# Two adaLN transformer layers on one core: token halves staggered across the stage boundaries

## The diff under test

1. A norm is now made of two parts, one for each half of the tokens (`NormPart`), whose steps are called one by one from the stages around them. The root is taken on VectorE with integer operations and three Newton steps; the activation `Sqrt` is gone.
2. Output projection of attention 0: half 0 is done within the last attention unit, half 1 in a block of its own, beside the norm of half 0.
3. Expert stages: the norm of half 1 is finished in them, beside the first `up` products of half 0. In the first and last units the halves are taken one after the other (`up_index`, `down_index`). The tail of experts 0 holds the norm of half 0 of the next stage. Router 0 is turned ahead of unit 1 and router 1 after unit 5 (before: after units 1 and 4). For 8 groups the choice uses `max` and `match_replace` in place of comparisons of all pairs, and the scores are copied by ScalarE.
4. Attention 1 holds the norm of half 1 at its start and of half 0 of the next stage in its last value products. The weights of experts 1 are loaded in it, and their eight slots lie in the buffers of the queries and keys (`hold`); eight units are split ahead, once the last scores are done, where four were.
5. GpSimd waits for the router's choice before it splits further units.
6. The store is part of experts 1, in four pieces.

The core of the diff:

```diff
+    def invert(self, dve):
+        nc, order = self.nc, self.order(dve)
+        order.done += 9
+        bits, guess = self.var[:].bitcast(I32), self.r0[:].bitcast(I32)
+        order.link(nc.vector.tensor_scalar(guess, bits, 1, None, ALU.arith_shift_right))
+        order.link(nc.vector.tensor_scalar(guess, guess, -1.0, RSQRT_GUESS, ALU.mult, ALU.add))
+        for step in range(RSQRT_STEPS):
+            root = self.r0 if step % 2 == 0 else self.rstd
+            better = self.rstd if step % 2 == 0 else self.r0
+            order.link(nc.vector.scalar_tensor_tensor(self.r1[:], root[:], -0.5, root[:], ALU.mult, ALU.mult))
+            order.link(nc.vector.tensor_tensor(self.r1[:], self.r1[:], self.var[:], ALU.mult))
+            order.link(nc.vector.scalar_tensor_tensor(better[:], self.r1[:], 1.5, root[:], ALU.add, ALU.mult))
+        nc.vector.scalar_tensor_tensor(self.nmr[:], self.mv[:, :, 0], -1.0, self.rstd[:], ALU.mult, ALU.mult)\
+            .then_inc(self.rstd_ready, 1)
...
 # first_norm (norm 0a), VectorE
+            for part in parts:
+                part.stats(dve)
+                part.invert(dve)
+            for part in parts:
+                part.scale_dve(dve)
+            mod.columns(dve, chip.ps[:, BANKS - 1, 0:6 * NC], mod.mm_done)
...
 # attention0_heads, TensorE
+                    if u == UNITS - 1 and kt == OUT_TURN:
+                        pe.wait_ge(max_free, m_place["turn", u - 1][0] + 1)
+                        ao.turn(pe, 0, T_BANKS)
+                    if u == UNITS - 1 and kt == OUT_PRODUCTS:
+                        ao.products(pe, 0, M_BANKS)
                     values(u * STEPS + kt - LAG)
+            ao.done(pe, 0)
+            norm.turn_in(pe)
             for step in range(UNITS * STEPS - LAG, UNITS * STEPS):
                 values(step)
             turn(UNITS - 1)
...
 # attention0_output, TensorE and VectorE
+            ao.turn(pe, 1, T_BANKS)
+            ao.products(pe, 1, M_BANKS)
+            parts[0].turn_back(pe)
+            ao.done(pe, 1)
+            parts[1].turn_in(pe)
...
+            parts[0].invert(dve)
+            ao.keep_lo(dve, 1, T_BANKS)
+            parts[0].scale_dve(dve)
+            ao.residual(dve, 1, M_BANKS)
+            parts[0].finish_scale(dve)
+            parts[1].stats(dve)
+            parts[0].finish_low(dve)
...
 # Router.choose
+        if G == 8:
+            for j in range(NJ):
+                order.mark(nc.vector.max(best[:, j, :], gsum[:, j, :]))
+            order.settle()
+            order.link(nc.vector.memset(best[:, :, top_groups:8], -BIG))
+            for j in range(NJ):
+                order.mark(nc.vector.match_replace(gmask[:, j, :], best[:, j, :], gsum[:, j, :], -BIG))
+            order.settle()
+            order.link(ts(gfill[:], gmask[:], -BIG, -BIG, ALU.not_equal, ALU.mult))
+            order.link(tt(m4, b, fill, ALU.add))
...
 # experts, GpSimd
+            pool.wait_ge(router.cw_ready, 1)
+            for k in range(exp.early, STATIC):
                 exp.split_unit(pool, order, k, 0, k)
...
 # experts, TensorE
+            for e in range(NP):
+                up(e, 0)
+            if gated:
+                begun.turn_back(pe)
+                router.logits(pe, 0)
+                begun.done(pe)
+                router.logits(pe, 1)
+                down(0, 0)
+                router.turn_scores(pe)
+                up(0, 1)
+                mod.products(pe, router.BANK + 1)
+                down(0, 1)
+                pe.wait_ge(mod.kept, 1)
+                router.turn(pe)
+            else:
+                router.logits(pe, 0)
+                begun.turn_back(pe)
+                down(0, 0)
+                begun.done(pe)
+                router.logits(pe, 1)
+                up(0, 1)
+                router.turn_scores(pe)
...
+            if TU:
+                first, second = n_units - 2, n_units - 1
+                up(first, 0)
+                down(first - LAG, 0)
+                up(second, 0)
+                down(first - LAG, 1)
+                for d in range(n_units - TD, n_units):
+                    down(d, 0)
+                up(first, 1)
+                pe.wait_ge(added, NC)
+                next_parts[0].turn_in(pe)
+                down(n_units - TD, 1)
+                up(second, 1)
+                for d in range(n_units - TD + 1, n_units):
+                    down(d, 1)
+                next_parts[0].turn_back(pe)
+                pe.wait_ge(added, 2 * NC)
+                next_parts[1].turn_in(pe)
+            else:
...
+                turn_out(pe, 0)
+                down(n_units - 1, 1)
+                turn_out(pe, 1)
...
 # attention1, TensorE: start, and end of the last layer
+            fold(0, SECOND)
             project(K_FIRST)
+            pe.wait_ge(vo_lo_done, 2)
             project(Q_FIRST)
-            pe.wait_ge(vo_lo_done, 2)
+            before.turn_back(pe)
             project_v(0)
+            before.done(pe)
...
+                if last_layer:
+                    values(1, 0, 0, NJ // 2)
+                    pe.wait_ge(o_lo, LAST * OB + 1 + NC)
+                    after[0].turn_in(pe)
+                    values(1, 0, NJ // 2, NJ)
+                    values(1, 1, 0, NJ // 2)
+                    after[0].turn_back(pe)
+                    values(1, 1, NJ // 2, NJ)
+                    pe.wait_ge(o_lo, LAST * OB + 1 + OB)
+                    after[1].turn_in(pe)
...
+        @block.gpsimd
+        def _(pool):
+            router.split(pool)
+            pool.wait_ge(s_mm, LAST * NJ + NJ)
+            exp.split(pool)
```

More of the change, by code:

```diff
@@ L193, in _, with __init__ @@
                                           chip.ps[:, half * NC + c, :])
[L196 to L218, removed]
+class NormTiles:
+    def __init__(self, chip, ctx, name, xn=None, hf=None):
+        n = f"ln{name}_"
+        self.xn = chip.sb(n + "xn", [P, 4, D], ctx=ctx) if xn is None else xn
+        self.hf = chip.sb(n + "hf", [P, NC, HALF], ctx=ctx) if hf is None else hf
+        self.shared = hf is not None
+        self.st = chip.sb(n + "st", [P, 4, 6], ctx=ctx)
+        self.mv = chip.sb(n + "mv", [P, 4, 2], ctx=ctx)
+        self.small = [chip.sb(n + s, [P, 4], ctx=ctx) for s in ("var", "r0", "r1", "rs", "nm")]
@@ L220, in _, with first_norm @@
+def first_norm(nc, chip, parts, beside, mod):
+    block_of = nc.Block()
+    with block_of as block:
         @block.gpsimd
         def _(pool):
-            for weights in beside:
-                weights.split(pool)
+            beside.split(pool)
         @block.tensor
         def _(pe):
[L227 to L247, removed]
+            for part in parts:
+                part.turn_in(pe)
@@ L248, in _ @@
+            mod.products(pe, BANKS - 1)
+            pe.wait_ge(mod.ready, 1)
+            for part in parts:
+                part.turn_back(pe)
             chip.keep_busy(0, 3)
@@ L251, in _ @@
         def _(dve):
[L252 to L261, removed]
@@ L299, in _ @@
[L299 to L316, removed]
+            mod.activate(act)
@@ new lines, in attention0_output, with _ @@
+def attention0_output(nc, chip, ao, parts, beside, exp, T_BANKS, M_BANKS):
+    with nc.Block() as block:
+        @block.sync
+        def _(sp):
+            for weights in beside:
+                weights.load(sp)
+            exp.load(sp)
+            exp.load_rest(sp)
+        @block.gpsimd
+        def _(pool):
+            for weights in beside:
+                weights.split(pool)
+            exp.split(pool)
+        @block.tensor
+        def _(pe):
+            ao.turn(pe, 1, T_BANKS)
[3 more added lines that the diff above has]
+            parts[1].turn_in(pe)
@@ L1091, in __init__, with add_slots, up_index, down_index @@
         self.w_split, self.down_mm, self.order_sem = (chip.sem(n + s) for s in ("ws", "dm", "po"))
+    def add_slots(self, n, ctx):
+        for i in range(len(self.w_hi), min(n, self.slots)):
+            self.w_hi.append(self.chip.sb(f"{self.name}wh{i}", [P, self.wall], F32R, ctx))
+            self.w_lo.append(self.chip.sb(f"{self.name}wl{i}", [P, self.wall], F32R, ctx))
+    def up_index(self, e, half):
+        NP, first = self.n_plain, self.n_units - self.tail_ups
+        if e < NP:
+            return half * NP + e
+        if e >= first:
+            return 2 * first + half * self.tail_ups + e - first
+        return 2 * e + half
+    def down_index(self, d, half):
+        NP, first = self.n_plain, self.n_units - self.tail_downs
+        if d < NP:
+            return half * NP + d
+        if d >= first:
+            return 2 * first + half * self.tail_downs + d - first
+        return 2 * d + half
     def place(self, i, pos, ring, back=0):
@@ L1121, in load, with load_rest @@
     def load(self, sp):
-        for e in range(self.early + self.RAWS):
+        for e in range(self.RAWS):
+            self.load_unit(sp, e, 0, e)
+    def load_rest(self, sp):
+        for e in range(self.RAWS, self.early + self.RAWS):
```

(155 more changed lines are left out.)

746 lines of the change are left out of this document (448 added, 298 removed).

## The computation

```python
x = L0_attn_X                                    # (1, 1024, 256)
mod = (_silu(L0_c) @ L0_wmod).reshape(1, 6, 1, -1)
sa, ca, ga, sb, cb, gb = (mod[:, i] for i in range(6))
ga = (2 * (ga >= 0) - 1) * jnp.maximum(jnp.abs(ga), 0.25)      # gb likewise
h = _layernorm(x) * (1 + ca) + sa
x = x + ga * _L0_attn_ref(h, ...)    # 32 query heads, 8 key heads of 8, then @ Wo
h = _layernorm(x) * (1 + cb) + sb
x = x + gb * _L0_ffn_ref(h, ...)     # 16 experts, best 2 of 4 groups, best 4; silu(g) * u; plus a shared expert
# layer 1: the same frame, with
#   _L1_attn_ref: four attentions in a row, one head of 256, q = x @ Wq[i] + bq[i] and so on
#   _L1_ffn_ref:  64 experts of 64, best 4 of 8 groups, best 6; relu(.)**2; plus a shared one
```

## Where the time went without the edit

| | |
|---|---|
| time, median of 3 | 1157.38 us (1157.35 to 1161.06) |
| profiled execution | 1155.84 us, span 1154.0 us |
| mean granted TensorE clock | 0.976 of full speed |
| busy TensorE / VectorE / ScalarE / GpSimd | 1066.9 / 808.5 / 606.9 / 212.6 us |
| DMA | 50.73 MB, mean 44 GB/s |

### One profiled run, no edit

One profiled execution on the slowest core, in us unless ns is written; L12 is line 12 of the kernel. 1 busy time (PEld: TensorE's weight loads), 2 busy tenths in 40 slices (PEclk: granted clock), 3 DMA queues, 4 the chain that ended last, 5 costly groups with the idle time before them and its releaser, 6 DMA issues. The chain is left out here.

```text
span 1154.0 us, 15343 instructions
## 1 busy us (share of the span) xinstructions
PE 1066.9 (92%) x5508; PEld 711.7 (62%) x5508; DVE 808.5 (70%) x1155; ACT 606.9 (53%) x837; POOL 212.6 (18%) x164
## 2 busy tenths in 40 slices
PE   7889898999999998799999799999999978999997
PEld 6443333333333333487888588888888856788885
DVE  7588888888888881657666666474737566777766
ACT  3336777777777777422222454353535245666663
POOL 4200101101011000234544000000000035644430
PEclk8879999999999999889999999999999999999999
DMA  4000000000000000304331100000000022854541
GB/s 139 0 1 1 1 1 1 1 1 1 1 1 1 1 1 1 111 24 153 118 118 60 27 11 19 1 18 0 0 0 1 1 60 69 205 145 137 141 127 59
DMA packets 27624, 50.73 MB, mean 44 GB/s; under 512 B 7184, under 2 KB 14096, under 8 KB 27568
## 3 DMA queue, kind: packets, MB, share of 16 engines
q1 hardware_dynamic: 27568, 49.99, 14.7%
HBM read 48.61 MB, written 1.38 MB: 43 GB/s over the span
## 5 line engine op out<-in xcount | busy, mean ns | idle before, releaser
L801 DVE TENSOR_REDUCE ac_mxp<-ps 128x2 f32<-128x1024 f32 (+1 forms) x337 | 311.1, 963 | 56.3 <-PE ps L617 56.2
L776 ACT ACTIVATE ac_p<-ps 128x1024 f32<-128x1024 f32 x256 | 248.0, 1024 | 69.7 <-PE ps L628 66.4
L617 PE MATMUL ps<-a_kk,ac_qa 64*128 64x512 f32 x512 | 163.9, 477 | 35.7 <-DVE ac_mxp L801 31.1
L617 PEld LDWEIGHTS ps<-a_kk,ac_qa 64*128 64x128 f32 x512 | 68.9, 188 | 150.1 <-DVE ac_mxp L801 120.5
L1282 ACT ACTIVATE e_a<-ps 128x512 f32<-128x512 f32 x102 | 61.1, 599 | 155.4 <-PE ps L325 154.6
L628 PE MATMUL ps<-ac_qb,a_kk 64*128 64x512 f32 x512 | 136.7, 437 | 3.2 <-ACT ac_p L776 1.6
L642 PE MATMUL ps<-ac_p,a_vall 128*32 128x512 f32 x1024 | 136.8, 608 | 0.1
L1196 DVE TENSOR_TENSOR e_hl<-e_hf,e_hh 128x512 fp32r<-128x512 f32 x96 | 99.2, 1073 | 40.1 <-ACT e_hh L1301 39.4
L325 PE MATMUL ps<-h_hi,e_wh 128*128 128x512 f32 x272 | 108.6, 399 | 0.0
L325 PE MATMUL ps<-h_lo,e_wh 128*128 128x512 f32 x272 | 107.9, 397 | 0.0
L325 PE MATMUL ps<-h_hi,e_wl 128*128 128x512 f32 x272 | 106.9, 393 | 0.0
(11 more groups left out here) (270 smaller groups left out, 1797.6 us busy)
## 6 DMA issues: line engine op xcount, KB each, us to landing
e_cwb<-e_cwd SPq DMA_DIRECT2D x64, 256.0 KB, 3.8
e_raw<-in_experts SPq DMA_DIRECT2D x34, 256.0 KB, 2.6
e_cwb<-e_cwd SPq DMA_DIRECT2D x16, 512.0 KB
e_raw<-in_experts SPq DMA_DIRECT2D x17, 384.0 KB, 3.1
mo_w<-in_wmod SPq DMA_DIRECT2D x2, 1536.0 KB, 8.6
x_tok<-in_x SPq DMA_DIRECT2D x2, 512.0 KB, 4.6
out_x<-s_o SPq DMA_DIRECT2D x2, 512.0 KB, 3.2
ap_rk<-in_rep_k SPq DMA_DIRECT2D x1, 512.0 KB, 8.3
```

The lines of the kernel that those rows point to most:

```text
L617: last = nc.tensor.matmul(ps[:, bank + i, :], qa[rows, u % 2, j * P:(j + 1) * P], kk[g % 2][rows, h, half * HALF:(half + 1) * HALF], start ...
L776: nc.scalar.activation(probs[:, step % SLOTS, pair::2, :], ps[:, bank:bank + 2, :], ACT.Exp, scale=SCALE).then_inc(score_free, 1)
L801: nc.vector.tensor_reduce(flat[:, p:p + size], ps[:, bank:bank + size, :], AX.X, ALU.max)\
```

## Measured

Run time went down by 0.69%.

The kernel after took 1149.78 us (median of 7 runs, 1147.83 to 1152.41) against 1157.35 us before (7 runs, 1154.68 to 1161.06): ratio 0.9931, interval 0.9913 to 0.9949. It is 7.6 us faster; 28 us were forecast. The profiled execution took 1149.81 us, its span is 1148.0 us (before: 1155.84 and 1154.0).

A forecast was written before the change was run, and what follows sets the result against it. TensorE was taken as almost always busy inside long stages, losing time only at three boundaries and both ends. Savings of 10 + 9 + 8 + 2.5 - 1.5 = 28 us gave about 1130 us, range 1117 to 1145.

The forecast's parts named there:

- first norm: Start of the kernel: the norm inverts twice in thirteen small steps; 1.5 us lost.
- first boundary: Attention 0's output projection to the first router product, 28.3 us before: half 0's projection and both norms overlapped, net 10 us off.
- second boundary: End of experts 0 into attention 1, 16 us before: expert tail hides half 0's norm, projections run beside half 1's; net 9 us.
- third boundary: End of attention 1 to the router's start at 942.7 us, 17 us before: half 0 hidden in last value products; net 8 us.
- store: End of the kernel: one barrier fewer, half 0 sent early, four copies of 2.5 us shrink to one on the path; 2.5 us.
- thirteen small steps: The norm at the kernel's start, which now inverts twice: these steps were to cost 1.5 us.
- 18 us off the chain: Between attention 0 and experts 0: credit for a shorter chain, before charges of 3 and 5 us left net 10 us.
- 3 us for the last attention unit: Last unit of attention 0: charge for crowding it with half 0's output projection, 3 us.
- 5 us for the choice of experts: Start of experts 0: charge because the choice, formerly under four units of expert products, has too few under it; 5 us.
- waits of about 3 us in the tail: Tail of experts 0: its last units, pushed together by halves, should wait some 3 us, leaving net 9 us.
- run of identity matmuls of 3.6 us: Between experts 0 and attention 1: TensorE's 10.1 us there included 3.6 us of unread identity products and a second such run.

## Looking back

### Why the direction was right and the size wrong

Forecast were 28 us in five terms. The two traces show 6.0 us between their ends, and the timed medians 7.6 us. Term by term, from the traces:

| term | forecast, us | found, us |
|---|---|---|
| first norm, done in two halves | −1.5 | −6.2 |
| first boundary, with the crowded last attention unit | +10 | +1.5 |
| second boundary, with the tail of experts 0 | +9 | +5.9 |
| layers of attention 1 | 0 | −1.1 |
| third boundary, with the tail of attention 1 | +8 | +8.1 |
| stage of experts 1 behind its first weighed product | 0 | −4.5 |
| store | +2.5 | +2.4 |
| sum | 28 | 6.0 |

(The terms found are rounded one by one; unrounded they add up to 6.00.)

**The main cause of the gain is that half 0's norm runs under the last products of the stage before.** At the third boundary it was tested: with that norm alone moved behind the last value products the kernel took 1155.6 us, against 1149.8 us with it hidden and 1157.9 us for the kernel before. Those 5.8 us are most of the whole gain of 7.6 us; the second boundary, built the same way, gave as much by the traces (not tested by a run), and the losses below took it back. In the trace of the run without hiding, TensorE waited 5.12 us for the norm and then ran at about half its rate for some 8 us. So the claim "third boundary, net 8 us" was right in mechanism. Its size came out too (8.1 us up to the first weighed product), but that was partly luck: the forecast gave no working for the 8, the hidden norm is worth 5.8 of it, and VectorE's choice of experts, which the forecast didn't count there, became shorter in the same stretch. From its first step to its last it took 22.8 us before and 15.9 us after (timelines of VectorE, before and then after):

```profile
946.89 0.69 DVE L1008 TENSOR_TENSOR r_sb<-ps,r_b 128x512 f32<-128x512 f32 x1 [4.52 <-PE ps L974]
969.03 0.69 DVE L1059 TENSOR_TENSOR r_cw<-r_m,r_wi 128x512 f32<-128x512 f32 x1
...
944.34 0.69 DVE L1146 TENSOR_TENSOR r_sb<-ps,r_b 128x512 f32<-128x512 f32 x1 [3.82 <-PE ps L1107]
959.56 0.69 DVE L1209 TENSOR_TENSOR r_cw<-r_m,r_wi 128x512 f32<-128x512 f32 x1
```

TensorE waits 5.29 us for what comes of this chain even so (see experts 1 below). A choice as long as before would probably have eaten most of the boundary's gain (6.9 of 8.1 us, an estimate from these rows); no run tested it.

**The step that failed first was the price of the first norm, forecast at 1.5 us.** I counted thirteen small steps of VectorE. But at the start of the span little other work runs, so the second half's whole chain is on the path: statistics, root, and then the modulation columns, behind both halves. In the trace after, the statistics of half 1 start at 18.60 us and the modulation columns at 25.97; with one chain for all tiles the columns started at 20.38. And TensorE turns nothing back until the columns are done, after 7.93 us of waiting (timelines of VectorE and TensorE after):

```profile
18.60 1.42 DVE L262 BATCH_NORM_STATS2 ln_st<-ps 128x6 f32<-128x256 f32 x4
25.97 0.16 DVE L141 COPY mod<-ps 128x12 f32<-128x12 f32 x1
27.20 3.04 PE L253 MATMUL ps<-ident,ln_xn 128*128 128x128 f32 x13 [7.93 <-DVE mod L151]
```

ScalarE's first copy of attention outputs came at 114.12 us, before at 107.92. With the old norm put back alone the kernel took 1144.3 us, 5.5 us less. With one chain for all tiles but the root still on VectorE it took 1146.2 us, 3.6 us less, and attention's first outputs came at 109.80 us, against 109.67 with the root on ScalarE. So most of the loss is the norm in two halves; the engine of the root may add up to 1.9 us, and the runs don't settle that. Two of VectorE's steps there, in the trace after:

```profile
14.85 0.16 DVE L280 TENSOR_TENSOR ln_r<-ln_r,ln_var 128x4 f32<-128x4 f32 x1
15.05 1.40 DVE L281 SCALAR_TENSOR_TENSOR ln_r<-ln_r,ln_rs 128x4 f32<-128x4 f32 x1
```

Steps of the same four columns take 0.16 us or 1.4 us. The one chain, in the run with the old norm put back, had two such slow steps as well (1.34 and 1.46 us), so the split norm is not the reason for them; but it has more steps to be caught.

**The first boundary was forecast at 10 us net and gave 1.5, the largest miss.** The forecast took 18 us off the chain and charged 3 us for the last attention unit and 5 us for the choice of experts. Two things were wrong. First, TensorE's way through the block was taken as the path, and no other engine's. A block ends with its slowest engine, and that was GpSimd: it waited 8.42 us for expert weights queued behind 1.5 MB of modulation weights, and TensorE then waited 9.23 us at the next block. With the expert weights loaded first, on top of the one-chain norm, the kernel took 1139.2 us against 1144.3 us without: 5.1 us. With that edit alone it took 1148.2 us, only 1.6 us less than 1149.8, which is not clear of the noise; so the size of this cause is open between the two. Second, hiding half 0's output projection in the last attention unit was worth nothing measurable: that unit grew by 5.4 us, not 3. With the projection put back into the block the kernel took 1150.4 us, no different from 1149.8. That test has a flaw: in the block VectorE then met GpSimd's splits, and twelve small steps took 6.5 us in place of 2.4. Whether the projection would win in the block without that meeting wasn't tried. The 5 us charged for the choice of experts can't be found as a wait: TensorE waited 0.54 us for the first weighed product after, 1.70 us before.

The meeting of VectorE and GpSimd has a name in the Trainium skill: "SBUF — State Buffer", section "SBUF: two separate sides", says that VectorE's second pair of ports is shared with GpSimd, as an exclusive lock held for a whole instruction. The trace with the projection put back agrees: VectorE's step of 1.65 us ends at 479.01, with GpSimd's split at 478.98.

**The second boundary was forecast at 9 us and gave 5.9 in the traces**: 2.6 us lost in experts 0 up to its last residual step and 8.5 us gained behind it. The forecast's waits of about 3 us in the tail are near the 2.6 us seen, so the boundary itself gave less than was credited. The run of identity matmuls of 3.6 us had filled a wait, so leaving it out need not save anything. None of this was tested by a run of its own.

**The 4.5 us lost within experts 1 weren't in the forecast.** They lie behind the first weighed product. Just ahead of it TensorE waited 5.29 us, where before it had waited 2.12. The new order turns the router's choice only after unit 5: its weights were ready at 960.25 us and TensorE turned them at 962.47, 2.2 us later (before: ready at 969.72, turned at 969.78). TensorE's timeline before, and then after:

```profile
981.10 0.50 PE L1237 MATMUL ps<-e_hh,e_wh 128*128 128x512 f32 x1 [2.12 <-ACT e_hh L1301]
...
962.47 1.03 PE L1115 MATMUL ps<-ident,r_cw 128*64 128x128 f32 x8
...
972.99 0.80 PE L1465 MATMUL ps<-e_hh,b_qkh 128*128 128x512 f32 x1 [5.29 <-ACT e_hh L1579]
```

The wait itself is not part of the 4.5 us: it ends where they begin, and both traces have the same number of expert products ahead of it. What it leaves behind is the clock, 0.65 for the next 7 us where it was 1.00 before (windows of the kernel before, and then after):

```profile
981.00:988.00 7.00, 6.91 (x30) 5.62 (x31) 4.52 (x6) 5.24 (x10) 3.94 (x3) 1.00 1.04 222
973.00:980.00 7.00, 7.00 (x21) 5.52 (x22) 2.47 (x4) 3.35 (x7) 0.14 (x1) 0.65 1.05 242
```

That is 21 products in place of 30, about 2.1 us at 0.23 us a product. Another 0.8 us is the turning of half 0's state for the store, which now stands between the last products (1139.35 to 1140.13). The remaining 1.6 us aren't explained. An earlier turn wasn't tried, so the causes of this term are read, not shown.

A wait thus costs more than its length. After the 9.23 us at the first boundary the clock granted between 485 and 490 us was 0.50, the lower level of 1.2 GHz, and 0.69 in the next 5 us (windows of the kernel after):

```profile
485.00:490.00 5.00, 1.26 (x3) 1.11 (x4) 1.06 (x7) 0.00 (x0) 2.86 (x2) 0.50 0.47 140
490.00:495.00 5.00, 5.00 (x21) 3.80 (x21) 2.56 (x10) 3.84 (x7) 0.00 (x0) 0.69 0.05 19
```

The Trainium skill, "TensorE: Matmul & The Clock Gate", Part 1 (The HAM clock gate), says that the throttled rate is the default and that activity releases it; these two windows agree.

Of the 20.4 us that were missing against the forecast, the two repairs bring back 10.6 us (1139.2 us together). Of the 9.8 us left, the traces put 4.5 in experts 1, 3.1 at the second boundary and 1.1, unexplained, in the layers of attention 1; the rest, about 1 us, is less than what the traces (6.0 us) and the medians (7.6 us) differ by. The range, 1117 to 1145 us, lay too low, since the terms were priced by TensorE's waits before and nothing was charged for the new waits at the start and at the block's end.

### What to carry to other kernels

- Split a norm into halves only where other products hide one half; at the start of a kernel, where nothing hides it, the second half's chain is added to the path (with the norm in one piece the kernel took 5.5 us less here).
- When work moves out of a block, ask which engine now ends the block, and look at the queue in front of that engine's data: a load ordered behind 1.5 MB of weights that weren't needed yet kept the block open, at a cost of 1.6 to 5.1 us.
- When a wait gets shorter, ask which chain ends next behind it. Here the router started 8.3 us earlier, and TensorE then waited 5.29 us for the choice.
- Moving work into a stage with no idle time isn't hiding it; hidden is what runs under a wait, or what takes a wait out of the chain.

### What the runs showed of the hardware

- Dependent VectorE steps on 128x4 elements take 0.16 to 0.17 us and start 0.2 us apart; beside GpSimd's splits of 1.5 to 1.8 us one of them takes up to 1.65 us, even one with a single input (`TENSOR_SCALAR` on int32). Twelve of them took 2.4 us undisturbed and 6.5 us disturbed.
- An inverse root by integer guess and Newton steps on VectorE let the next VectorE work start 2.1 us later than `Sqrt` on ScalarE with a reciprocal (22.51 against 20.38 us), both chains with some slow steps beside GpSimd; attention's first outputs came 0.13 us later (109.80 against 109.67 us).
- After waits of 5.29 and 9.23 us TensorE's first 128x512 product took 0.80 and 0.76 us, in place of 0.39 to 0.50. After waits of 2.6 to 3.4 us it was one or the other: 0.76 us (after 2.65 us) and 0.47 us (after 3.38 us).
